# Moving the attention's first exponential and its searches within the first chunk

### What is the reference?

```python
def _L3_gnn_ref(inp, adj, W, a, wtrans):
    h = inp @ W
    Wh1 = h @ a[:F_out, :]
    Wh2 = h @ a[F_out:, :]
    e = jax.nn.leaky_relu(Wh1 + Wh2.T, ALPHA)
    mask = adj > 0
    attention = jax.nn.softmax(jnp.where(mask, e, NEG_INF), axis=1)
    negative_attention = -jax.nn.softmax(jnp.where(mask, -e, NEG_INF), axis=1)
    h_prime = attention @ inp
    h_prime_negative = negative_attention @ inp
    h_prime_double = jnp.concatenate([h_prime, h_prime_negative], axis=1)
    new_h_prime = h_prime_double @ wtrans
    return jax.nn.elu(new_h_prime)
...
h = jnp.maximum(_layernorm(x, axis=-1), 0.0)
x = x + _L3_gnn_ref(h, adj, L3_gnn_W, L3_gnn_a, L3_gnn_wtrans)
```

### What does the change do?

ScalarE makes the exponential of step 0 after the copy of Y tile 28 instead of after tile 31. TensorE starts the attention once 28 tiles are copied and waits for all 32 at step 1. VectorE makes the two searches of step 0 ahead of that step's subtraction, not behind it. The searches of the first chunk, which were two in each of steps 0 to 4 and one in each of steps 5 to 10, are now 2, 2, 2, 1, 1, 1, 2, 1, 1, 1, 2 over steps 0 to 10. The DMA queue issues each row's load one place earlier against the mask loads.

```diff
--- before.py
+++ after.py
@@ -593,8 +593,10 @@
                     for n in range(NC - 2, NC):
                         spill_u(n)
                     later = [(0, 4), (0, 5), (0, 6), (0, 7), (1, 0), (1, 1)]
+                    next_row(TPC + 1, 0)
                     for n, (cc, g) in enumerate(later):
-                        next_row(TPC + 1 + n // 2, n % 2)
+                        if n + 1 < len(later):
+                            next_row(TPC + 1 + (n + 1) // 2, (n + 1) % 2)
                         next_mask(cc, g)
                 else:
                     for n in range(4):
@@ -954,11 +956,16 @@
                                                bias=uv_sb[:, j, 1:2], alpha=ALPHA)
                 ins.then_inc(edge_ready, 1)
 
+            def exponents(c, k):
+
+                act.wait_ge(lin_ready, c * QPC + k + 1)
+                slots = quads[k % RING]
+                nc.scalar.activation(slots, slots, ACT.Exp, scale=1.0 if k < QPH else -1.0).then_inc(p_ready, 1)
+
             def att_chunk(c, first, last):
                 for k in range(QPC):
-                    act.wait_ge(lin_ready, c * QPC + k + 1)
-                    slots = quads[k % RING]
-                    nc.scalar.activation(slots, slots, ACT.Exp, scale=1.0 if k < QPH else -1.0).then_inc(p_ready, 1)
+                    if k > 0 or not first:
+                        exponents(c, k)
                     if k == 3 and not first:
                         averages(c - 1, 1)
                     if k == 6:
@@ -1011,7 +1018,9 @@
             for j in range(24, 28):
                 y_copy(j)
             mask_exponents(0, 1)
-            for j in range(28, NT):
+            y_copy(NT - Y_BANKS)
+            exponents(0, 0)
+            for j in range(NT - Y_BANKS + 1, NT):
                 y_copy(j)
             att_chunk(0, True, False)
             for c in range(1, NC - 1):
@@ -1480,6 +1489,8 @@
             SEARCHES = 4 * TPC
             SHIFT = 11
             AHEAD = QPC - SHIFT
+            FIRST_FOUND = [2, 2, 2, 1, 1, 1, 2, 1, 1, 1, 2]
+            assert sum(FIRST_FOUND) == SEARCHES and len(FIRST_FOUND) == SHIFT
 
             def searches(c, k, first, last):
 
@@ -1487,9 +1498,15 @@
                     return []
                 if k >= SHIFT:
                     return [] if isinstance(c, int) and c == NC - 2 else [(c + 2, k - SHIFT)]
-                if first and k < AHEAD:
-                    return [(c + 1, 2 * k), (c + 1, 2 * k + 1)]
+                if first:
+                    return [(c + 1, m) for m in range(sum(FIRST_FOUND[:k]), sum(FIRST_FOUND[:k + 1]))]
                 return [(c + 1, AHEAD + k)]
+
+            def search(found):
+
+                for c_m, m in found:
+                    dve.wait_ge(row_used, c_m * SEARCHES + m)
+                    extreme(m // 4, m // 2 % 2, m % 2, rows[:, m // 2 % 2, :])
 
             def att_chunk(c, ch, first, last):
                 for k in range(QPC):
@@ -1497,18 +1514,19 @@
                     slots = quads[k % RING]
                     if k == SHIFT and not last:
                         shifts(c + 1, ch)
-                    if q == 0:
-                        dve.wait_ge(ab_ready, c * 2 + (s + 1))
                     found = searches(c, k, first, last)
                     for c_m, m in found:
                         if m % 2 == 0:
                             dve.wait_ge(row_in[m // 2 % 2], (c_m * TPC + m // 4 - 3) * 16)
+                    if first and k == 0:
+                        search(found)
+                    if q == 0:
+                        dve.wait_ge(ab_ready, c * 2 + (s + 1))
                     dve.wait_ge(edge_ready, c * QPC + k + 1)
                     nc.vector.tensor_tensor(slots, slots, AB[:, 2 * s + 1:2 * s + 2, :].to_broadcast([P, QD, CH]),
                                             ALU.subtract).then_inc(shifted, 1)
-                    for c_m, m in found:
-                        dve.wait_ge(row_used, c_m * SEARCHES + m)
-                        extreme(m // 4, m // 2 % 2, m % 2, rows[:, m // 2 % 2, :])
+                    if k > 0 or not first:
+                        search(found)
                     if k == 3 and not first:
                         reciprocals(c - 1, 1, ch)
                     if k == QPH + 3:
@@ -1816,6 +1834,8 @@
                     if k == QPH + 4 and not last:
                         spread_rows(0, c + 1)
                     pe.wait_ge(p_ready, c * QPC + k + 1)
+                    if c == 0 and k == 1:
+                        pe.wait_ge(y_evac, NT)
                     for jj in range(QD):
                         j = q * QD + jj
                         for t in range(TPC):
@@ -1854,7 +1874,7 @@
                 projected(j)
             pe.wait_ge(ones_set, 1)
             pe.wait_ge(ht_evac, NC)
-            pe.wait_ge(y_evac, NT)
+            pe.wait_ge(y_evac, NT - Y_BANKS)
             att_chunk(0, False)
             for c in range(1, NC - 1):
                 att_chunk(c, False)
```

### What does the profiler show before the change?

How to read it: one execution, slowest core, us unless ns; L and a number is a source line. 1 busy time by engine, 2 the same in 40 slices (tenths; PEclk the granted TensorE clock), 3 DMA queues, 4 the chain that set the end, 5 groups by cost and what they waited for, 6 DMA issues and landing times.

```text
span 2089.6 us, 25853 instructions
## 1 busy us (share of the span) xinstructions
PE 2035.6 (97%) x10420; PEld 1477.7 (71%) x10420; DVE 1326.6 (63%) x2040; ACT 1010.2 (48%) x1333; POOL 53.6 (3%) x88
## 2 busy tenths in 40 slices
PE   5999999999999999999999999999999999999998
PEld 4888875555545555554555588888888888888887
DVE  7855440101044232343548899999999999999774
ACT  7765440000021010101104679797877788787973
POOL 0010430000000000000000000000000000000000
PEclk9999999999999999999999999999999999999999
DMA  9997351101222132301157546344444435361200
GB/s 383 399 350 266 122 199 44 38 24 41 81 51 81 41 81 81 119 31 61 59 118 300 169 161 221 127 181 146 181 146 167 177 141 185 115 233 66 101 21 11
DMA packets 102392, 288.24 MB, mean 138 GB/s; under 512 B 45184, under 2 KB 52096, under 8 KB 85760
## 3 DMA queue, kind: packets, MB, share of 16 engines
q1 hardware_dynamic: 95888, 274.52, 37.6%
q10 hardware_dynamic: 6384, 12.06, 1.6%
HBM read 245.11 MB, written 33.06 MB: 133 GB/s over the span
## 4 chain that ended last, share of the span: by engine, by line
PE 92%; DVE 3%; DMA 3%; ACT 1%; issue 1%; SPq 0%; POOL 0%; DVEq 0%; ACTq 0%
PE ps L1822 41%; PE ps L1733 32%; PE ps L1593 9%; PE ps L1750 7%; PE ps L1792 2%; DMA work<-in_adj_t 1%; DMA feat<-in_adj 1%; DMA big<-in_adj_t 1%; PE ps L1671 0%; DVE acc L1117 0%; ACT big L683 0%; PE ps L1699 0%; DVE feat L1426 0%; DVE stat L1163 0%; DVE feat L1175 0%
## 5 line engine op out<-in xcount | busy, mean ns | idle before, releaser
L1733 PE MATMUL ps<-big,feat 128*128 128x512 fp8e4 x3072 | 669.2, 380 | 4.2 <-DVE feat L1246 4.2
L1733 PEld LDWEIGHTS ps<-big,feat 128*128 128x128 f16 x3072 | 300.7, 98 | 366.5 <-DVE feat L1246 5.2
L1822 PE MATMUL ps<-big,work 128*128 128x257 f32 x2048 | 451.9, 382 | 5.3 <-ACT work L961 5.3
L1822 PE MATMUL ps<-big 128*128 128x257 f32 x2048 | 449.3, 380 | 1.1 <-ACT big L961 1.1
L1822 PEld LDWEIGHTS ps<-big,work 128*128 128x128 f32 x2048 | 389.8, 191 | 60.8 <-issue 4.8
L1822 PEld LDWEIGHTS ps<-big 128*128 128x128 f32 x2048 | 389.1, 190 | 56.0 <-ACT big L961 1.5
L1593 PE MATMUL ps<-feat,big 128*128 128x256 f16 x2048 | 224.8, 273 | 0.0
L1593 PEld LDWEIGHTS ps<-feat,big 128*128 128x128 fp8e4 x2048 | 199.7, 98 | 23.7
L683 ACT ACTIVATE big<-big 128x2048 bf16<-128x2048 f32 (+1 forms) x124 | 182.5, 1489 | 13.8 <-DMA big<-in_adj_t 13.6
L953 ACT ACTIVATE big<-feat,uv_sb 128x512 f32<-128x512 f32 x256 | 163.2, 710 | 15.7 <-PE ps L1822 15.7
L688 ACT ACTIVATE ln<-ln 128x4 f32<-128x4 f32 x24 | 4.9, 205 | 338.8 <-DVE ln L1057 338.8
(11 more groups left out here) (165 smaller groups left out, 1331.4 us busy)
## 6 DMA issues: line engine op xcount, KB each, us to landing
big<-in_adj_t SPq DMA_DIRECT2D x64, 1024.0 KB, 4.9
feat<-in_adj SPq DMA_DIRECT2D x56, 1024.0 KB, 6.9
big<-in_adj_t SPq DMA_DIRECT2D x80, 512.0 KB, 10.2
feat<-h_spill SPq DMA_DIRECT2D x31, 512.0 KB, 4.2
work<-in_adj_t SPq DMA_DIRECT2D x27, 512.0 KB, 7.8
x_spill<-work SPq DMA_DIRECT2D x24, 512.0 KB, 2.7
h_spill<-work SPq DMA_DIRECT2D x24, 512.0 KB, 3.6
feat<-in_adj_t SPq DMA_DIRECT2D x21, 512.0 KB, 9.8
```

The costliest lines, as they stand in the source:

```text
L1733: ins = mm(ps[:, bank + f, :], parts[:, j, h, f * P:(f + 1) * P], adj_units[:, c, j, :], start=(fresh and h == 0), stop=(end and h == 1), ...
L1822: ins = mm(ps[:, 4 * s + t, 0:YW], quads[k % RING][:, jj, t * P:(t + 1) * P], Yb[:, j, s, :], start=(j == 0), stop=(j == NT - 1), skip_gro ...
```

### How long did it take before?

| what | value |
|---|---|
| time, median of 3 runs | 2091.73 us (2091.61 to 2093.78) |
| the profiled execution | 2091.36 us, span 2089.6 us |
| TensorE busy | 2035.6 us, 97% of the span |
| VectorE busy | 1326.6 us, 63% |
| ScalarE busy | 1010.2 us, 48% |
| chain that ended last | TensorE 92%, VectorE 3%, DMA 3% |
| products with Y, L1822 | 451.9 + 449.3 us busy |
| loads of 1024 KB into big from in_adj_t | 4.9 us from issue to landing (median) |

### Did it help?

The edit hardly moved the run time (+0.18%).

The change makes the kernel slower by 0.18%: 2095.66 us (2093.68 to 2097.38, 22 runs) against 2091.85 us (22 runs), ratio 1.0018, 95% interval 1.0011 to 1.0024. The profiled execution took 2095.91 us with a span of 2094.1 us, 4.5 us more than before. In it the last part of the projection starts at 1163.87 us against 1162.58 us before, so everything ahead of the attention's products is 1.29 us late already. The change does not touch that part, and this time differs from trace to trace: over the seven kernels with the change or a part of it, it lies between 1160.99 and 1164.29 us. Times of the two traces are compared with that offset in mind.

A forecast was written before the change was run, and what follows sets the result against it. It took VectorE's chain from step 2's row load to step 12's exponential to cap TensorE's gain at 0.60 us, with TensorE setting the pace after. Sum: 2091.73 - 0.6 = 2091.1 us, range 2089.0 to 2093.2.

The forecast's parts named there:

- the slow first pair: TensorE's first 64 product records in the attention, 16.75 us against 14.14 us later; forecast to shrink by up to 2.6 us.
- This gain: TensorE's first product some 4 us earlier, near 1176.5 us; nearly all expected to be lost before the chunk ends.
- VectorE has the same number of operations: Steps 2 to 10: twelve searches remain before and after, without idle time, so steps 11 and 12 come at the same times.
- The load of the row of step 2 lands as before: Adjacency row load issued at 1173.47 us; new load order starts only behind it, subtraction at 1185.31 us, VectorE idles longer.
- the way to the slower side: Second row's load delays the first by up to 4.9 us, less 0.6 slack: 2096.0 us; slower by over 0.2%: 0.05.
- A slack of 0.6 us at step 12: Step 12's exponential ends at 1269.67 us, its product starts at 1270.27 us; TensorE can gain at most 0.60 us.
- The gain of 0.6 us: Whole kernel: the forecast saving, from 2091.73 to 2091.1 us.
- The range: Whole kernel: forecast time 2091.1 us, between 2089.0 and 2093.2 us.
- The chance of 0.88: Whole kernel: time within 0.2% of before; beside it 0.07 for faster and 0.05 for slower by over 0.2%.

### Why was the prediction wrong?

The main cause of the 3.8 us (0.18%) is one late load. The mask of step 7 is now issued behind a row load that must wait for a search, and the new spread has moved that search from step 4 to step 6. The mask load leaves at 1220.86 us instead of 1209.52 us, ScalarE waits 6.97 us for it with the exponential of step 6 and the scores of step 8 queued behind, and VectorE idles 2.95 us. With that one load put ahead of its row load, and all else as changed, the kernel took 2091.94 us beside 2091.29 us for the kernel before: 0.65 us over it by the medians, 1.5 us by the ratio of 1.0007, instead of 3.8.

- **The first product starts about 4 us earlier and the slow first pair is gone.** Right. It starts at 1177.61 us against 1180.48 us, which is 4.2 us earlier once the 1.29 us that this trace is late from earlier parts are taken off. The wait of 4.00 us vanished and the first 64 records took 14.19 us, not 16.75. But TensorE then waited 6.40 us at step 2 and met the lower clock there (granted 0.50; 17.09 us for 64 records), so the slow stretch had moved, not gone.
- **This gain is lost, as VectorE's chain from step 2 hangs on a row load that the change does not hasten.** Right. With searches and order of loads as before and only the early start kept (the next mask load held until the row was in), the kernel took 2091.92 us against 2091.88 us. With that row loaded ahead of the mask load and the two small stores, and the order of the other loads put back, it took 2088.28 us, 3.6 us less than before.
- **From step 2 to step 12 VectorE has the same number of operations, so steps 11 and 12 come at the same times.** This step failed. Twelve searches are left in both, but I counted VectorE's work and took for granted that masks and scores would be there. The order of the queue was read only up to the first row load. Its later places tie masks to searches: the first of the two searches of step 6 has to end, at 1220.38 us, before the mask of step 7 may leave. From the subtraction of step 2 to the exponential of step 11 the chain took 78.10 us, not 74.96.
- **It took both halves of the change, the new order of the loads and the new spread of the searches.** The new order with the searches spread as before took 2091.58 us (ratio 1.0003), as the releasing search then lies in step 4 and the mask leaves at 1209 us. The new spread with the old order took 2092.82 us (ratio 1.0008), as the mask then leaves at 1208.42 us.
- **The load of the row of step 2 lands as before.** This was slightly off. It landed 12.40 us after its issue against 11.84 us. I had named the next row load, which now leaves while this one is in flight, as the way to the slower side, with 4.9 us for it and an end at 2096.0 us. The landing came 0.56 us later, so that the measured 2095.66 us is close to this figure is chance. What moves this landing is not settled. With the early start and the old order the row took 13.4 and 13.6 us, and 12.0 us when the next mask load and the row load behind it were held until it was in. But with the new order it took 12.0 to 12.5 us although that mask load left as soon. The Trainium skill, page "DMA: Bandwidth & Descriptors", section "Two DMAs through the same engine are not ordered", says that descriptors within one queue of an engine start in order but are pipelined. The trace agrees in that the loads overlap: in the changed kernel the next row load left 3.7 us behind this one, while it was in flight.
- **A slack of 0.6 us at step 12 caps the gain.** The slack fits: the excess of 4.99 us at the exponentials of steps 11 and 12 became 4.44 us at TensorE. The gain of 0.6 us itself did not show; with the early start alone it was 2091.92 us against 2091.88 us.
- **The range.** The one that I gave ended at 2093.2 us, since it allowed for the landing of the row and for the scatter of the runs, and not for a load that a search holds back. The chance of 0.88 was for a time within 0.2% of before. At 0.18% the time lies within it, but by another way than the one forecast.

One thing stays open. Leaving out the 1.29 us by which that one trace is late from earlier parts, the traces give 0.56 + 3.14 - 0.60 = 3.1 us, and the medians 3.8. Single traces scatter by about that much, and no run tells the rest apart.

### What carries over to other kernels?

A queue that issues loads in a fixed order ties every load to the waits of all loads ahead of it. When work that frees buffers is moved or spread, go through the whole order and ask of each load what it now waits for and who needs its data: a mask load that left 11.3 us later cost more than the whole early start was worth. TensorE, started 4 us sooner, gained only what its slowest supplier, VectorE, allowed; moving the load on which that supplier's chain begins gave 3.6 us. So find this load first.

### What did the runs show of the hardware?

The row load of 1 MB took 11.8 to 13.6 us from issue to landing behind two stores of 2 KB, where the median of such loads is 6.9 us over the kernel. The two stores themselves took 10.1 to 11.2 us to land, as the median of the two. In the stretch of 14 us around it in the kernel before, the DMA view counts 1088 packets under 512 B, out of 1356 in all:

```profile
DMA packets 1356, 2.20 MB, mean 157 GB/s; under 512 B 1088, under 2 KB 1088, under 8 KB 1088
...
feat<-in_adj SPq DMA_DIRECT2D x2, 1024.0 KB, 9.6
u_spill<-uv_sb SPq DMA_DIRECT2D x2, 2.0 KB, 10.1
```

The row loads that the kernel before issues later land in 4.7 to 8.3 us. Issued ahead of the stores and of a mask load of 1 MB, the row of step 2 landed in 6.4 us. So two stores of 4 KB in all go with a slow load. They are not shown to be its cause: the stores alone were not moved, and two row loads at 1126.6 us, right behind two other loads of 1 MB, took 9.4 and 11.5 us.

I had not expected that an earlier start, with not a load moved in the order, could go with a later landing of a load that it needs. With the order and the searches as before, ScalarE freed a mask buffer sooner, the next loads left sooner, and the row on the critical chain landed after 13.6 us, 1.8 us later than before. With those loads held it landed after 12.0 us.
